# A quarter unit's low part moved to GpSimd, with new orders on ScalarE and TensorE

## What was changed

In each pair `i` from 1 on, the second half of the low part of up unit `(i - 1, 1)` (128x1536 values) is split in two. GpSimd forms the first 768 columns, in `first_of_up`, once the weighting of the pair has been posted and after its copy `write_twice(i + 2)`. VectorE forms the other 768, in `rest_of_up`, after it has waited for GpSimd's part; this now stands behind `cold_gT_lo`. ScalarE copies the turned picks out (`put_part`) ahead of `cold_gT_hi`, and an evacuation of gathered rows stands between the two halves of the next high part. TensorE does `scatter(i - 2, 1)` behind the second down product in odd pairs, and the first gathering step ahead of `cold_up(i - 1, 1)`, where it had stood between its halves.

```
--- before.py
+++ after.py
@@ -448,6 +448,7 @@
         gT_done = sem("gT_done")
         gThi_ready = sem("gThi_ready")
         gTlo_ready = sem("gTlo_ready")
+        shared_lo = sem("shared_lo")
         summed = sem("summed")
         x3_ready = sem("x3_ready")
         out_ready = sem("out_ready")
@@ -816,8 +817,22 @@
             for t in range(NT):
                 pool.wait_ge(norm_ready, NT + t + 1)
                 nc.gpsimd.tensor_tensor(xt[:, t, :], xt[:, t, :], nf[:, t, :], ALU.add).then_inc(x3_ready, 1)
-            for i in range(PAIRS):
+            def first_of_up(i):
+
+                n = up_unit(i - 1, 1)
+                pool.wait_ge(hi_ready[n % 2], 2 * turn_of(n) + 2)
+                pool.wait_ge(gw_ready, 1 + HOTS + i + 1)
+                part = slice(0, HALF // 2)
+                nc.gpsimd.tensor_tensor(ring_half(wlo, n, 1)[:, :, part], ring_half(raw, n, 1)[:, :, part],
+                                        ring_half(whi, n, 1)[:, :, part].bitcast(F32), ALU.subtract)\
+                    .then_inc(shared_lo, 1)
+
+            for i in range(3):
                 write_twice(i)
+            for i in range(1, PAIRS):
+                if i + 2 < PAIRS:
+                    write_twice(i + 2)
+                first_of_up(i)
 
 
         @block.scalar
@@ -1165,11 +1180,12 @@
                 cold_silu(i)
                 sum_hi_part(i - 1, 0, 0)
                 sum_hi_part(i - 1, 0, 1)
+                put_part(i)
                 cold_gT_hi(i)
-                put_part(i)
-                ring_hi(nxt[0])
+                ring_hi(nxt[0], (0,))
                 if moves_of(i):
                     x_hi_part(i // 2 + 1, moves_of(i)[0])
+                ring_hi(nxt[0], (1,))
                 sum_hi_part(i - 1, 1, 0)
                 if len(moves_of(i)) > 1:
                     x_hi_part(i // 2 + 1, 1)
@@ -1766,6 +1782,16 @@
                     dve.wait_ge(hi_ready[n % 2], 2 * turn_of(n) + j + 1)
                     nc.vector.tensor_tensor(ring_half(wlo, n, j), ring_half(raw, n, j), ring_half(whi, n, j).bitcast(F32),
                                             ALU.subtract).then_inc(lo_ready[n % 2], 1)
+
+            def rest_of_up(i):
+
+                n = up_unit(i - 1, 1)
+                dve.wait_ge(hi_ready[n % 2], 2 * turn_of(n) + 2)
+                dve.wait_ge(shared_lo, i)
+                part = slice(HALF // 2, HALF)
+                nc.vector.tensor_tensor(ring_half(wlo, n, 1)[:, :, part], ring_half(raw, n, 1)[:, :, part],
+                                        ring_half(whi, n, 1)[:, :, part].bitcast(F32), ALU.subtract)\
+                    .then_inc(lo_ready[n % 2], 1)
 
             def cold_gT_lo(i):
 
@@ -1850,8 +1876,8 @@
                 cold_weigh(i)
                 sum_lo_part(i - 1, 0, 0)
                 sum_lo_part(i - 1, 0, 1)
-                ring_lo(up_unit(i - 1, 1), (1,))
                 cold_gT_lo(i)
+                rest_of_up(i)
                 ring_lo(nxt[0], (0,))
                 if moves_of(i):
                     x_lo_part(i // 2 + 1, moves_of(i)[0])
@@ -2553,17 +2579,21 @@
 
             for i in range(1, PAIRS):
                 cold_down(i, 0)
-                if i >= 2:
+                if i >= 2 and i % 2 == 0:
                     scatter(i - 2, 1)
                 if len(sides(i)) == 2:
                     if i == 1:
                         pe.wait_ge(put_ready, 1)
                     cold_down(i, 1)
+                if i >= 2 and i % 2 == 1:
+                    scatter(i - 2, 1)
                 cold_up(i - 1, 0)
                 turn_picks(i)
                 cold_turn(i)
                 scatter(i - 1, 0)
-                cold_up(i - 1, 1, [partial(move_rows, i // 2 + 1, step, i) for step in moves_of(i)[0:2]])
+                if i < PAIRS - 1:
+                    move_rows(i // 2 + 1, moves_of(i)[0], i)
+                cold_up(i - 1, 1, [partial(move_rows, i // 2 + 1, step) for step in moves_of(i)[1:2]])
                 for step in moves_of(i)[2:]:
                     move_rows(i // 2 + 1, step)
 
```

## What the kernel has to compute

```
x = x + gnn(layernorm(x))
h = x2 @ hasher_w.T ; sim = h @ keys.T            # x2 = layernorm(x), 256 experts
vals, idx = top_k(sim, 4) ; w = softmax(vals)
for k in range(4):
    proj = silu(einsum('btd,btdp->btp', x2, values_down[idx_k]))   # 1024 -> 32
    o    = einsum('btp,btpd->btd', proj, values_up[idx_k])         # 32 -> 1024
    out += o * w_k
x = x + out * scale
```

## Baseline

| what | value |
|---|---|
| median of 3 runs | 621.89 us (621.74 to 622.39) |
| profiled execution | 622.37 us, its span 620.6 us |
| busy over the span | PE 93%, VectorE 86%, ScalarE 66%, GpSimd 40% |
| low parts of cold halves in 478 to 612 us, on VectorE | 56, 1.75 us each |
| PE's weight loads waiting for the weighting (L1754), 478 to 612 us | 8.5 us in 7 waits, longest 1.9 us |
| GpSimd waiting for the turn of the picks, 478 to 612 us | 92.2 us in 5 waits |
| chain of waits, 505 us to the end | VectorE's low parts (L1767) 30.6%, ScalarE's high parts (L1052) 10.2% |

### Its profile

The page is one execution under the profiler, slowest core; times in us unless marked ns, Lnnn a source line. Parts: engine busy times, 40 slices in busy tenths (PEclk is TensorE's granted clock), DMA queues, the critical chain, the costliest instruction groups (busy, mean ns, idle before and its releaser), DMA issues.

```text
span 620.6 us, 9232 instructions
## 1 busy us (share of the span) xinstructions
PE 577.0 (93%) x2900; PEld 454.1 (73%) x2900; DVE 536.2 (86%) x803; ACT 409.5 (66%) x582; POOL 248.1 (40%) x346
## 2 busy tenths in 40 slices
PE   2999999999999999999999979999989899899997
PEld 2877777777665556566777857998877788787875
DVE  5999869949899999989587989957569999999997
ACT  3864789975676555639176553544559889788883
POOL 4026797529947999366100600994000000000000
PEclk9999999998999999999999998999979999999999
DMA  8998133253300000018339108956357998999961
GB/s 297 333 360 314 74 136 135 73 201 135 136 1 2 2 2 0 2 55 309 126 144 324 75 0 307 350 157 202 125 183 266 339 308 297 342 317 314 351 211 69
DMA packets 58553, 114.40 MB, mean 184 GB/s; under 512 B 5605, under 2 KB 38757, under 8 KB 58506
## 3 DMA queue, kind: packets, MB, share of 16 engines
q1 hardware_dynamic: 57898, 112.96, 52.3%
q0 software_dynamic: 160, 0.66, 0.3%
q10 hardware_dynamic: 448, 0.20, 0.1%
HBM read 112.74 MB, written 1.05 MB: 183 GB/s over the span
## 4 chain that ended last, share of the span: by engine, by line
PE 30%; DVE 21%; issue 7%; POOL 6%; ACT 6%; DMA 1%; DVEq 1%; ACTq 0%; POOLq 0%
DVE wlo L1767 9%; PE ps L1917 3%; ACT whi L1052 3%; PE ps L1919 3%; PE ps L1918 3%; PE ps L2150 3%; POOL pen L739 2%; POOL oh_src L741 2%; PE ps L2421 2%; PE ps L2422 2%; PE ps L2457 2%; PE ps L1885 2%; PE ps L2385 2%; POOL pen L746 1%; DVE wlo L1202 1%
## 5 line engine op out<-in xcount | busy, mean ns | idle before, releaser
L846 ACT ACTIVATE whi<-raw 128x2048 fp32r<-128x2048 f32 x44 | 83.3, 1910 | 23.8 <-PE ps L1919 7.0
L1389 DVE SCALAR_TENSOR_TENSOR ps<-ps,xt 128x1024 f32<-128x1024 f32 x79 | 96.4, 1221 | 1.1 <-PE ps L1943 1.0
L1202 DVE TENSOR_TENSOR wlo<-raw,whi 128x2048 fp32r<-128x2048 f32 x39 | 88.4, 2288 | 8.0 <-ACT whi L846 7.6
L1917 PE MATMUL ps<-whi,nT 128*128 128x512 f32 (+1 forms) x200 | 79.2, 396 | 0.5 <-DVE wlo L1767 0.5
L1918 PE MATMUL ps<-whi,nT 128*128 128x512 f32 (+1 forms) x200 | 76.1, 380 | 0.0
L1919 PE MATMUL ps<-wlo,nT 128*128 128x512 f32 (+1 forms) x200 | 76.0, 380 | 0.0
L1767 DVE TENSOR_TENSOR wlo<-raw,whi 128x1536 fp32r<-128x1536 f32 x40 | 69.5, 1754 | 6.0 <-ACT whi L1052 5.8
L1941 PE MATMUL ps<-tab_src,ring 128*128 x146 | 64.2, 440 | 8.2 <-issue 4.3
L1052 ACT ACTIVATE whi<-raw 128x1536 fp32r<-128x1536 f32 x40 | 58.7, 1488 | 11.6 <-PE ps L2422 7.3
L809 POOL COPY pick_twice<-pick 128x256 f32<-128x256 f32 (+1 forms) x18 | 10.2, 598 | 137.9 <-PE ps L1885 137.7
L1943 PE MATMUL ps<-tab_dst,ring 128*128 x146 | 57.5, 394 | 0.0
(11 more groups left out here) (377 smaller groups left out, 1463.9 us busy)
## 6 DMA issues: line engine op xcount, KB each, us to landing
raw<-in_L_ffn_values_up_dram SPq DMA_DIRECT2D x102, 256.0 KB, 4.4
raw_third<-n_L_ffn_values_down_dram SPq DMA_DIRECT2D x54, 256.0 KB, 4.1
raw_fourth<-n_L_ffn_values_down_dram SPq DMA_DIRECT2D x48, 256.0 KB, 4.3
raw<-in_L_gnn_W_hh_dram SPq DMA_DIRECT2D x8, 1024.0 KB, 6.4
raw<-in_L_gnn_W_oo_dram SPq DMA_DIRECT2D x8, 1024.0 KB, 7.2
raw<-in_L_gnn_W_ho_dram SPq DMA_DIRECT2D x8, 1024.0 KB, 4.9
raw<-in_L_gnn_W_hn_dram SPq DMA_DIRECT2D x8, 1024.0 KB, 4.9
raw<-in_L_gnn_W_on_dram SPq DMA_DIRECT2D x8, 1024.0 KB, 5.2
```

What stands on the lines that cost most here:

```text
L846: nc.scalar.activation(half(whi, s, j, down), half(raw, s, j, down), ACT.Copy)\
L1202: nc.vector.tensor_tensor(half(wlo, s, j, down), half(raw, s, j, down), half(whi, s, j, down).bitcast(F32), ALU.subtract)\
L1389: nc.vector.scalar_tensor_tensor(out=bank(q, 2), in0=bank(q, 2), scalar=0.0, in1=wa_b[:], op0=ALU.max, op1=ALU.mult, accum_out=logit[:, i: ...
L1917: nc.tensor.matmul(o, a_hi, b_hi, start=start, stop=False)
```

## On the chip

About level: a run takes 0.42% less time than it did.

The changed kernel took 620.06 us (median of 20 runs), the kernel before 622.44 us in 20 runs beside it. The ratio is 0.9958 with a 95% interval of 0.9947 to 0.9969, so it is faster by about 2.6 us (1.9 to 3.3). The table therefore gives the time from the start of the weighting of pair 1 to the end of VectorE's last operation, read from one profile of each kernel; all that the change touches in pairs 1 to 8 lies in it.

What follows compares the result with a forecast made beforehand. The prediction took VectorE to set the pace in the cold pairs. It counted 0.3 us for each of eight pairs, 2.4 us, and predicted 619.5 us, with a range of 616.0 to 623.0 us.

Steps and rivals of the forecast that it cites:

- 0.3 us from the split in each of eight pairs: Pairs to which the change applies: some gain nothing, others about 0.4 us; counted as 0.3 us each, 2.4 us in all.
- VectorE sets the pace: Cold pairs: VectorE is busy 19.87 and 19.36 of 20 us, more than TensorE and ScalarE; no load wait shows.
- GpSimd would need about 1.9 us for its part, and VectorE would wait 0.1 to 0.4 us for it: Split low part: GpSimd's 768 columns take some 1.9 us; VectorE covers 1.29 and 0.55 us, then waits 0.1 to 0.4 us.
- A pair in which the copy of the picks comes late would gain nothing: Pairs with late turned picks: the copy holds GpSimd until 513.01 us, VectorE's rest ends near 515.9 us as today; no gain.
- The earlier evacuations on ScalarE would help where TensorE and ScalarE carry the chain: Where TensorE and ScalarE carry the chain, earlier evacuation of picks (0.59 us) and gathered rows helps rather than the split.
- GpSimd's accesses could stretch VectorE's operations, 625 us: Eight pairs: stretched operations or a 2.5 us GpSimd part cost 0.7 us each, a 3 us loss; slower by over 0.2%: 0.20.

## Review

### Why the prediction was right in its time and wrong in its sum

**The main cause of the gain is the scatter's new place on TensorE, with the split second.** Each was tried by itself, and the times here run from the weighting of pair 1 to the end of VectorE's work, in one profile of each kernel: 146.03 us before, 144.22 us with the scatter of odd pairs moved behind the second down product and nothing else, 145.08 us with the split alone, 143.48 us with the whole change. So the scatter's place gives 1.81 us by itself and the split 0.95 us. Taken out of the whole change, the first costs 0.94 us (144.42 us) and the second 0.81 us (144.29 us). The lead is small once the split is counted with the other new orders of ScalarE and TensorE: the two together, without the scatter, bring 1.61 us (144.42 us). The whole times are too noisy for these parts. They were 0.999 of the time before with the scatter moved alone (0.9965 to 1.0015) and 1.0011 with the split alone (0.9991 to 1.003), which excludes that the split alone brings the whole gain and shows nothing of its 0.95 us. The 2.55 us between 146.03 and 143.48 us are the gain of the measured times (ratio 0.9958, about 2.6 us).

**The time forecast was 619.5 us, 2.4 us less than before; 2.6 us less was measured.** It was put together as 0.3 us from the split in each of eight pairs. That sum is not what happened. The step that failed is that the split would carry the gain: in the changed kernel it was worth 0.81 us, a third of the forecast. The forecast didn't count the scatter's move at all, though the profile before had its price: VectorE waited 0.58, 0.58 and 0.96 us in pairs 3, 5 and 7 for the second half of the down product, held up by the scatter ahead of it on TensorE. With the scatter behind the product all three waits are gone. A term three times too large and one left out nearly cancelled; that the time came out was luck.

**VectorE sets the pace: right up to pair 6.** The 0.38 to 0.40 us taken from it between the weighting and the third low part (VectorE's first of the next pair's weights) of pairs 1, 2, 4 and 6 came out of the pair's time in full. The rest of pair 1 takes 14.65 us in both kernels (476.36 to 491.01 us before, 476.64 to 491.29 us after), and that of pairs 2 and 4 takes 15.85 and 15.84 us with the split and 15.84 and 15.85 us with the same orders and no split. In pair 7 the split gained only 0.08 us (14.49 us to the next weighting, 14.57 us with the same orders and no split), since VectorE then waited 0.60 us for a high part of ScalarE.

**GpSimd would need about 1.9 us for its part, and VectorE would wait 0.1 to 0.4 us for it: right where GpSimd was free and the pair full.** The 128x768 operations took 1.85 us, and in pairs 1, 2, 4 and 6 VectorE waited 0.32 us and the pair gained 0.4 us. In pair 7 it didn't wait, and in the last pair, whose turned rows are fewer, it waited 0.63 us.

**A pair in which the copy of the picks comes late would gain nothing: right for the split alone, wrong beside the scatter's move.** These are pairs 3 and 5. From the weighting to the third low part both took 4.01 us with the split alone, 3.99 us before; in the changed kernel they lost 0.43 and 0.46 us there. The forecast put the end of VectorE's rest (its own 768 columns) of pair 3 at 515.9 us, 24.9 us behind the weighting of pair 2 at 491.01 us; in the changed kernel it came 24.4 us behind it (514.69 + 0.96, less 491.29), 0.5 us sooner. But the forecast held the start of pair 3's weighting still, and that came sooner by more. Counted from the weighting of pair 2, that of pair 3 now comes after 19.85 us instead of 20.78 us, 0.93 us earlier, since the wait of 0.58 us is gone too. The turn of the picks, which releases GpSimd's copy of them, comes after 20.01 us instead of 20.38 us, only 0.37 us earlier, and it comes no later with the scatter in its old place (20.02 us). These are the turns of the picks and of the weighted rows on TensorE in pair 3, of the kernel before:

```profile
511.39 0.60 PE L1885 MATMUL ps<-ident,pick_twice 128*128 128x128 f32 x4
512.47 0.55 PE L1885 MATMUL ps<-ident,gw 128*128 128x128 f32 x3 [0.48 <-DVE gw L1754]
```

and of the changed kernel:

```profile
511.30 0.60 PE L1911 MATMUL ps<-ident,pick_twice 128*128 128x128 f32 x4
511.81 0.55 PE L1911 MATMUL ps<-ident,gw 128*128 128x128 f32 x3
```

Before, VectorE's weighting was what TensorE waited for (0.48 us); after, TensorE goes straight from one turn to the other. There TensorE's turn of the picks sets, through the copy, when GpSimd's part ends, and an earlier weighting doesn't move it. So the two savings overlap in pairs 3 and 5. With the scatter in its old place, VectorE's wait for GpSimd there was 0.74 us, and with it moved 1.14 us. That the copy is the cause was shown by putting it behind GpSimd's part: the wait fell from 1.14 to 0.30 us, and the stage from 143.48 to 142.04 us.

**The earlier evacuations on ScalarE would help where TensorE and ScalarE carry the chain: not so.** Without the split they changed nothing (144.29 us with all orders, 144.22 us with the scatter moved alone). They matter because of the split: with it they are worth 0.66 us together with the earlier gathering step on TensorE (145.08 us without these orders, 144.42 us with them, the scatter in its old place in both). The likely reason is that VectorE comes to the next high part earlier than ScalarE had it ready: with the split alone ScalarE began that part 0.86 us behind the high part of the turned rows, and 0.39 us behind it with the new orders. Which of the orders brings the gain was not tried.

**GpSimd's accesses could stretch VectorE's operations, 625 us: this didn't happen where the split works.** Beside GpSimd's part VectorE's two low parts of sums took 1.29 us (in pair 7 1.38 us, but 1.39 us without the split too) and that of the turned rows 0.55 us, as before. The Trainium skill, page "SBUF — State Buffer", section "Who interferes with whom", says that a VectorE instruction with at most one input in SBUF, outside certain modes, doesn't contend with GpSimd; the trace agrees, as these operations have one input in PSUM.

### What to carry to other kernels

Before work is moved to another engine, list the bottleneck engine's waits too: here three short waits for a product that stood behind less urgent work on TensorE were worth 1.81 us by themselves, half a low part in every pair 0.95 us by itself. When work goes to an idle engine, ask what stands ahead of it in that engine's list and who releases that; a copy that nobody needs for two pairs belongs behind a piece that someone waits for now. And two savings on one path don't add where a third engine sets the time at which they meet: the scatter's move brought 1.81 us alone and 0.94 us beside the split.

### What the runs showed of the hardware

GpSimd's copy of the picks and VectorE slow each other down when VectorE reads two operands from SBUF. The pair of copies took 0.74 us in pair 3 of the changed kernel, beside low parts of sums, which have one operand in PSUM, but 1.29 us in pair 2, beside a low part of weights and the weighting, which have both in SBUF. There the weighting took 1.02 us instead of 0.62 us. With the copy put behind GpSimd's part, the weighting took its short time in every full pair, and the operations then beside the copy were lengthened instead: the rest from 0.96 to 1.05 us, the next low part from 1.75 to 1.95 us, and the copies to 1.48 us. In pair 2, where the copy had not been late, the way from the weighting to the third low part fell from 4.00 to 3.70 us, and 0.20 us of this was lost again in the next low part. The same section of the Trainium skill's "SBUF — State Buffer" says that a VectorE instruction with two SBUF inputs contends with a GpSimd instruction that reads SBUF; the trace agrees. How such a conflict is resolved inside was not tried.
